# A gated spectral convolution on one core: where a table load, a subtraction and one statistic stand around the first convolutions

## The diff under test

Four places are edited.

- On ACT, `ahead(ACT.Exp)` moves from behind `deviation(1, 2)` to behind `second_hidden(3)`, that is behind tile 4's first two z images and the copies of tile 3.
- On POOL, the subtraction that makes `split_l` is done in two pieces: the nine taps' 576 columns where the whole was, and the other 320 behind a wait for `gm_in[0]` at 4, which the last instruction of the second `group_spread` of the first half sets.
- On DVE, one statistic fewer stands ahead of that `group_spread`, and one more behind the first z (eight images there, seven before).
- On TensorE, the wait for the whole low part ahead of the first pass becomes a wait for `split_hi`, and ahead of pass 1 of tile 0 a wait for both pieces stands (`split_lo` at 2).

```
@@ gpsimd
             pool.wait_ge(kan_rhs[0], 3)
             pool.wait_ge(split_hi, 1)
-            pool.tensor_tensor(split_l[:, :], split_src, split_h[:, :], ALU.subtract).then_inc(split_lo, 1)
+            taps_cols = slice(0, TAPS * HID)
+            pool.tensor_tensor(split_l[:, taps_cols], split_src[:, taps_cols], split_h[:, taps_cols], ALU.subtract).then_inc(split_lo, 1)
+            pool.wait_ge(gm_in[0], 4)
+            rest = slice(TAPS * HID, split_cols)
+            pool.tensor_tensor(split_l[:, rest], split_src[:, rest], split_h[:, rest], ALU.subtract).then_inc(split_lo, 1)
 
             pool.wait_ge(coef_ready[0], 1)
@@ scalar
             ahead(ACT.Sqrt)
             route_hidden(3)
             deviation(1, 2)
-            ahead(ACT.Exp)
             act.wait_ge(coef_ready[1], 1)
             z_high(4, (0, 1))
             conv_hidden(3)
             second_hidden(3)
+            ahead(ACT.Exp)
             z_high(5)
@@ vector
             image_coefficients(0)
-            statistics(HALF + 4, HALF + 6)
+            statistics(HALF + 4, HALF + 5)
             group_spread(0, 2)
-            statistics(HALF + 6, HALF + 9)
+            statistics(HALF + 5, HALF + 8)
             z_coefficients(0)
@@ vector
             z_high(0, (2, 3))
             z_low(0)
-            statistics(HALF + 9, NB)
+            statistics(HALF + 8, NB)
             channel_stats(1)
@@ tensor
-            pe.wait_ge(split_lo, 1)
+            pe.wait_ge(split_hi, 1)
@@ tensor, in taps(it, n, lo, hi)
+                if it == 0 and n == 1 and lo == 0:
+                    pe.wait_ge(split_lo, 2)
                 if part == 1 and lo == 0:
                     pe.wait_ge(zl_ready, it + 1)
```

## The computation

```
x = x + L0(gn(x))   # gate: pixel mean per channel, two KAN layers (splines), sigmoid; times gn(x)
x = x + L1(gn(x))   # below

r = relu(conv1x1(x)); r = relu(conv1x1(r)); r = conv1x1(r)
routeing = softmax(mean over pixels of r, over 4 filters)
s = relu(conv3x3(x)); s = conv3x3(s)
spatial_routeing = softmax(mean over pixels of s, over 4 filters)
xp  = star_scale * relu(x @ w_pw1)^2 + star_bias
xs  = irfft2(rfft2(xp) * mix(routeing, complex_weights))
out = (xp * mix(spatial_routeing, spatial_weights) + xs) @ w_pw2
```

## The kernel as it stood

| | |
|---|---|
| median of three executions | 262.64 us (261.87 to 264.9) |
| the profiled execution's own time | 261.35 us |
| its span (first to last instruction) | 259.5 us |
| TensorE busy | 241.2 us, 93% of the span |
| VectorE busy | 195.3 us, 75% |
| ScalarE busy | 161.3 us, 62% |
| GpSimd busy | 108.8 us, 42% |
| granted TensorE clock | 0.999 of full speed |

### One profiled run, no edit

One profiled execution on the slowest core, in us unless ns is written; L12 is line 12 of the kernel. 1 busy time (PEld: TensorE's weight loads), 2 busy tenths in 40 slices (PEclk: granted clock), 3 DMA queues, 4 the chain that ended last, 5 costly groups with the idle time before them and its releaser, 6 DMA issues.

```text
span 259.5 us, 6873 instructions
## 1 busy us (share of the span) xinstructions
PE 241.2 (93%) x2225; PEld 187.8 (72%) x2225; DVE 195.3 (75%) x548; ACT 161.3 (62%) x380; POOL 108.8 (42%) x196
## 2 busy tenths in 40 slices
PE   0697799999899999999999999999999999999995
PEld 0686665555445555886888888888888888888984
DVE  3988999964939635897679997858767768768683
ACT  2034486646865847755577677677676676775762
POOL 2422350220000002246464675765665665656763
PEclk9999999999999999999999999999999999999999
DMA  7999200000000000000010001010010010010001
GB/s 212 363 315 345 107 3 3 1 4 3 0 3 0 3 0 0 4 23 23 20 43 20 23 24 42 20 43 20 20 43 20 20 40 20 20 40 20 27 32 66
DMA packets 9483, 13.19 MB, mean 51 GB/s; under 512 B 732, under 2 KB 8924, under 8 KB 9332
## 3 DMA queue, kind: packets, MB, share of 16 engines
q1 hardware_dynamic: 9428, 12.80, 15.2%
q10 hardware_dynamic: 32, 0.08, 0.2%
HBM read 8.69 MB, written 4.19 MB: 50 GB/s over the span
## 4 chain that ended last, share of the span: by engine, by line
PE 68%; DVE 12%; issue 8%; POOL 4%; ACT 3%; DMA 3%; SPq 1%; POOLq 0%; DVEq 0%; ACTq 0%
PE bank L1192 19%; PE bank L1353 9%; PE bank L1299 8%; PE bank L1365 7%; PE bank L1286 6%; PE bank L1102 4%; PE bank L1372 4%; PE bank L1328 3%; DMA x_all<-in_x 3%; PE bank L1132 1%; POOL prod L417 1%; PE bank L1257 1%; PE bank L1207 1%; DVE stats L722 1%; PE bank L1342 1%
## 5 line engine op out<-in xcount | busy, mean ns | idle before, releaser
L416 POOL TENSOR_TENSOR prod<-t_re,t_im 128x256 f32<-128x256 f32 x31 | 22.6, 729 | 52.8 <-DVE t_re L1003 52.3
L984 DVE TENSOR_SCALAR xp<-sq_v,later_sb 128x512 f32<-128x512 f32 x32 | 17.6, 550 | 32.2 <-ACT sq_v L584 31.9
L1192 PE MATMUL bank<-z_all,split_h 128*64 128x450 f16 (+2 forms) x320 | 37.4, 374 | 1.8 <-ACT z_all L499 1.8
L1353 PE MATMUL bank<-later_sb,prod 128*128 128x128 f32 x256 | 36.3, 285 | 0.6 <-DVE prod L1087 0.4
L426 POOL TENSOR_TENSOR waves<-folded 128x128 f32<-128x128 f32 x31 | 14.1, 456 | 51.5 <-DVE eo L991 47.4
L1299 PE MATMUL bank<-later_sb,eo 128*128 128x128 f32 x256 | 34.2, 276 | 0.4 <-DVE eo L990 0.4
L1353 PEld LDWEIGHTS bank<-later_sb,prod 128*128 128x128 f32 x256 | 31.1, 192 | 4.4 <-POOL prod L417 2.3
L1299 PEld LDWEIGHTS bank<-later_sb,eo 128*128 128x128 f32 x256 | 31.1, 192 | 1.5 <-DVE eo L990 0.7
L1365 PE MATMUL bank<-qt,later_sb 128*128 128x256 f32 x124 | 31.9, 380 | 0.0
L614 ACT ACTIVATE folded<-bank,coef 128x128 f32<-128x128 f32 x31 | 11.4, 368 | 32.5 <-PE bank L1372 26.1
L1192 PEld LDWEIGHTS bank<-z_all,split_h 128*64 128x64 f16 x320 | 17.2, 110 | 16.9 <-issue 3.1
(11 more groups left out here) (175 smaller groups left out, 496.9 us busy)
## 6 DMA issues: line engine op xcount, KB each, us to landing
x_all<-in_x SPq DMA_DIRECT2D x8, 512.0 KB, 8.8
out<-x_all SPq DMA_DIRECT2D x32, 128.0 KB, 1.7
sp_t<-in_branch_s SPq DMA_DIRECT2D x1, 2560.0 KB, 15.7
later_sb<-in_later SPq DMA_DIRECT2D x1, 918.5 KB, 8.8
sym_all<-in_sym SPq DMA_DIRECT2D x1, 292.5 KB
early_sb<-in_early SPq DMA_DIRECT2D x1, 278.0 KB, 3.6
rwf_t<-in_branch_r SPq DMA_DIRECT2D x1, 256.0 KB, 12.3
kan_sb<-in_kan ACTq DMA_DIRECT2D x1, 80.8 KB, 3.3
```

Of the source, the lines that this page charges most:

```text
L416: pool.tensor_tensor(prod[:, :, :, 0, :], halved[0][:, :, 0], halved[1][:, :, 1], ALU.subtract).then_inc(prod_ready, 1)
L1192: last = mm(dst[:, :, rows_out, cols_out], w[:, t, :], pixels(z_all[:, b:b + 2, part, :])[:, :, rows_in, cols_in], start=(n == 0 and t in ...
L1353: last = mm(bank[1][:, odd * C:(odd + 1) * C], prod[:, m, odd].rearrange("p a s -> p (a s)"), pw2_t[:, m, :], start=(m == 0), stop=(m == 1))
```

## Forecast, written ahead of the run

TensorE holds 68% of the chain, so time is won only where it stands still or has not begun. 0.81 + 0.76 - 0.08 = 1.49 us off the 262.64 median gives 261.1, range 259.7 to 262.7.

## On the chip

The kernel now needs 0.63% less time.

The changed kernel took 260.47 us in the median of 17 executions (259.35 to 264.82), the kernel before 262.04 in the median of 17 (260.99 to 266.02): 1.57 us less. Now and then an execution of either kernel takes some 4 us longer; the ratios and spans from here on leave such ones out, the first trace of the changed kernel was one, and so the rows here are from a second (experiment e0_change, span 257.9); those of e4_whole_later and e7_another are such too, and only what does not hang on it is read from them. The ratio is 0.9937, with a 95% interval of 0.9918 to 0.9956. That lies within 1%, in the range, and on the forecast side; the sum had been 1.49.

What follows compares the result with a forecast made beforehand.

Steps and rivals of the forecast that it cites:

- the sum: Predicted total saving at the convolutions' start and at tile 4: 0.81 + 0.76 - 0.08 = 1.49 us.
- A: Tile 4: exponential's table load moved behind tile 3's copies, so ACT's z images and TensorE start earlier; saves 0.81 us.
- The rule of the Trainium skill: ACT's table load: 1283 ns plus about 1380 ns of drain, 2.66 us for each switch.
- B: Convolutions' start: POOL's subtraction in two pieces no longer holds VectorE's L808, which ends 0.50 us earlier.
- C: Convolutions' start: one statistic fewer on VectorE ahead of the second spread, saving 0.33 us; with B 0.76.
- D: Tile 0's third pass: later statistic makes TensorE wait at the second half's group means (L1110 before); costs 0.08 us.
- 1: Rival, convolutions' start: something other than POOL held L808, so B is 0 and the sum 1.06 us; chance 0.10.
- 3: Rival, load's new place: ACT drains first, 1.28 us more; TensorE waits 1.1, the sum falls to 0.4; chance 0.04.
- 4: Rival: the start's gain is given back behind 96 us; half of the sum arrives, 0.75 us; chance 0.08.
- 2: Rival, z coefficients: the second piece collides with L821 and L822, taking 0.42 us from the sum, leaving 1.07; chance 0.08.
- 5: Rival: POOL's second piece starves beside VectorE, TensorE's second pass waits 23 us, time 284; chance 0.02.

Runs made afterwards that it cites:

- e0_change: The changed kernel again, no edit, against the kernel before: ratio 0.9961, span 257.85 us against 259.25.
- e4_whole_later: The changed kernel with POOL's low-part subtraction undivided and all behind the second spread; against the kernel before: ratio 0.9955, span 258.5 us against 259.4.
- e7_another: The changed kernel with a second statistic moved behind the first z; against the kernel before: ratio 0.9951, span 258.2 us against 259.4.
- e5: The changed kernel with one more table load (sigmoid) ahead of the exponential's; against the kernel before: ratio 0.9968, span 259.2 us against 259.4.
- e1: The kernel before with only the exponential's table load moved behind second_hidden(3): ratio 0.9973, span 258.6 us against 259.25.
- e3: The kernel before with only one statistic moved behind the first z: ratio 1.0008, span 259.2 us against 259.25.
- e9: The kernel before with only the subtraction in two pieces and TensorE's waits for it, run again: ratio 0.9973, span 258.9 us against 259.4.
- e6: The changed kernel with a further 512-column memset on POOL behind the first piece, beside L812: span 258.1 us, of one execution.
- e8: The changed kernel with POOL making one tile 0 z image and second-half small matmuls later on TensorE; against before: ratio 0.9964, span 258.3 us against 259.4.
- e2: The kernel before with only the subtraction in two pieces and TensorE's waits for it, first run: ratio 0.9995, span 259.1 us.

## Afterwards

### Why the prediction was right

**A** was 0.81 in the sum and measured 0.79 and 0.80. Each step stood: ACT's images start with VectorE's, 0.16 of idle time stays, and the load's new place is covered, by 0.22. The rule of the Trainium skill that spoke against it ("ScalarE: Activation LUTs", section "What ACT_TABLE_LOAD costs") would have put A at an estimated -0.4; the load started 0.02 behind the read in the change, and the drain of 1380 ns does not show here. A second load with its scratch column cost ACT 1.52 in all (e5).

**B and C** were 0.76 in the middle of 0.69 to 0.83; measured were 0.85 to L750 (2.65 against 3.50), 0.02 past the upper end. The step that was too careful is the wait for the stir matmuls: I let L1114 start in the middle between L815's end and the end of the stir. It started at 28.18, 0.16 ahead of the modelled end of the last stir matmul, and took 0.57; L750 began at 28.83, behind its statistic and not behind the means. What held L808 is settled: the hold appears with the undivided subtraction (e1, e3), goes with the pieces (e9), moves with the subtraction to L824 (e4), and does not come from a POOL instruction that only writes (e6). The Trainium skill says the same ("SBUF — State Buffer", section "Who interferes with whom"): two-input VectorE work contends with POOL work that reads, the second to issue blocking in full; e4's 0.91 and e6's 0.15 agree. Two asides of the prediction were not right in this: with a first piece of 1.4 it had B at 0.35, and with a second of 1.88 it had L821 0.84 late, both as if the held instruction began only when POOL ends. It ends 0.03 to 0.04 behind POOL's end (L808, e4's L824). So by that row the first would be 0.48, and e4 measured 0.74 for the second. Neither stood in the sum.

**D**, the lost time at L1114 of the second half, was 0.08 (its working, 37.98 against 37.91, gives 0.07) and measured 0.05 to 0.06; the row of that matmul shows no wait. With a second statistic it becomes the bound (e7).

Together 1.56 was measured at tile 4, against 1.49. The predicted median of 261.1 lay 0.63 above the 260.47. Of that, 0.6 is not in the sum: the median of three executions that I set out from, 262.64, is 262.04 over 17.

**The rivals.** 1 fell with e9 and e4, 3 with e1 and e5's cover, 4 with the equal stretch behind tile 4. 2 did not come, as the second piece ended at 30.36 and L825 started at 30.66, 0.30 later, at its usual 0.17; e4 shows that its mechanism is real. 5 did not come: the second piece ran beside three statistics in 0.79, and the second pass did not wait for it.

### What to carry to other kernels

A tiny VectorE instruction that takes four times its usual length, and ends just behind a POOL instruction, is waiting for it: look for the same line elsewhere in the trace for its true price, and move or cut the POOL work so that it lies beside work that it leaves alone, here the statistics. A table load is worth moving to where ACT has slack, but the slack has to be read from the result that TensorE takes next, and here it was 0.22 us wide. A step that is moved back in TensorE's order is also moved back for whoever waits for it: in e8 ACT stood for the matmuls that came later, and TensorE in turn lost 0.63 waiting for ACT.

### What was not expected of the hardware

In the opening, TensorE's granted clock can fall although stir matmuls keep the engine busy. In the trace of e2 it was 0.77 and 0.67 in the stretches from 21 to 27 us, part of the time at the lower of its two levels (1.2 and 2.4 GHz), after matmuls had run since 9.41 with breaks of 1.30 us and less; in that of e1 it was 0.85 and 0.58 from 15 to 21 us. In e1 it fell on the stir ahead of the first KAN layer and cost little: the 1.42 for which TensorE waits there before were nearly enough, and VectorE stood 0.62 for the layer's result where it stood 0.47 before.

```profile
21.46 0.16 DVE L800 TENSOR_TENSOR k_in<-bank,k_in 16x16 f32<-16x16 f32 x1 [0.62 <-ACT k_in L470]
```

In e2 it fell on the stir ahead of the second KAN layer, whose result came 0.41 behind VectorE. It is not the program alone that decides: of the 179 executions behind the spans of this document, of all its kernels, 20 have the mean clock of these two traces, 0.993, and the others 0.999 or 1.000. What triggers it, no run here shows.

A one-input VectorE instruction of 16 columns was held to the end of a memset on POOL (e6: 0.25 instead of 0.17), and two z images took 0.90 instead of 0.73 beside a POOL instruction that makes a third (e8). So such work too is not always free beside POOL, unlike the statistics, which took 0.33 each beside POOL's subtraction as without it.
